# Self-attention with four of sixteen evacuations on ScalarE, register scales, one-input masked copies and unread products on TensorE

### What does this kernel compute?

```python
def _fq(x, delta, zp, n_bits):
    xi = _round_ste(x / delta) + zp
    xq = jnp.clip(xi, 0.0, 2.0 ** n_bits - 1.0)
    return (xq - zp) * delta
...
def _attn(x, ctx, wq, wk, wv, wo, bo, dq, dk, dv, dw):
    ...
    sim = jnp.einsum('bhid,bhjd->bhij', _fq(q, dq, 128.0, 8), _fq(k, dk, 128.0, 8)) * SCALE
    attn = jax.nn.softmax(sim, axis=-1)
    out = jnp.einsum('bhij,bhjd->bhid', _fq(attn, dw, 0.0, 8), _fq(v, dv, 128.0, 8))
    out = out.transpose(0, 2, 1, 3).reshape(b, n, D)
    return out @ wo + bo
...
h1 = _ln(x, ln1_g, ln1_b)
x = _attn(h1, h1, a1_wq, a1_wk, a1_wv, a1_wo, a1_bo, d_q1, d_k1, d_v1, d_w1) + x
```

### What was edited?

- Heads 3 and 7 of each half (4 of 16) are evacuated by ScalarE as max(0, 1279 - x), which is 255 minus the clipped weight. TensorE adds a product of a tile of -255 with the values, so that these heads come out negated, and their rows of the output weights are negated once ahead.
- ScalarE takes the scale of the scores from a register, not from a tile.
- GpSimd's masked copy of a pair of heads, one two-input instruction, becomes two instructions with one input and a per-partition scalar; its loop over tiles is unrolled.
- TensorE makes two products of 256 columns after the values of each head but the last, whose result nothing reads.
- VectorE's three steps of statistics go to three heads, with semaphores in place of drains.

```diff
+IDLE = 2
+EVA = (3, 7)
...
+        def evacuations(h):
+            on_act = h % HH in EVA
+            own = [u for u in range(H) if (u % HH in EVA) == on_act]
+            return "sa_pta" if on_act else "sa_pt", own.index(h), len(own)
...
             def sa_mask(t, pair):
-                h, half = 2 * pair, 2 * pair // HH
-                g.tensor_tensor(QM[:, h:h + 2, :], QT1[:, half, bass.ds(t * P, P)].unsqueeze(1).broadcast_to((P, 2, P)),
-                                head_of16[:, h % HH:h % HH + 2].unsqueeze(2).broadcast_to((P, 2, P)), ALU.mult).then_inc(signal("sa_qm"), 1)
+                for h in (2 * pair, 2 * pair + 1):
+                    mm = g.tensor_scalar(QM[:, h, :], QT1[:, h // HH, t * P:(t + 1) * P], head_of[:, h % HH:h % HH + 1], 1.0, ALU.mult, ALU.mult)
+                mm.then_inc(signal("sa_qm"), 1)
...
-            with pool.Fori(1, T - 1) as t:
-                sa_tile(t, False)
-            sa_tile(T - 1, True)
+            for t in range(1, T):
+                sa_tile(t, t == T - 1)
...
+            def sa_evacuated(t, h):
+                if h < 0:
+                    t, h = t - 1, h + H
+                if isinstance(t, int) and t < 0:
+                    return
+                name, before, of = evacuations(h)
+                pe.wait_ge(signal(name), t * of + before + 1)
+
             def sa_transposes(t, h):
                 k = t * H + h
                 pe.wait_ge(signal("sa_rn"), k + 1)
-                if not (isinstance(t, int) and k < 2):
-                    pe.wait_ge(signal("sa_pt"), k - 1)
+                sa_evacuated(t, h - 2)
...
             def sa_values(b, t, h):
-                pe.wait_ge(signal("sa_pt"), t * H + h + 1)
+                sa_evacuated(t, h)
                 if h == 0:
                     pe.wait_ge(signal("sa_on"), t)
+                on_act = h % HH in EVA
                 for c in range(TB):
-                    mm = pe.matmul(MP[:, 0, h * HD:(h + 1) * HD], PT[:, h % 2, c * P:(c + 1) * P],
-                                   V1[:, b * TB + c, h * HD:(h + 1) * HD], start=c == 0, stop=c == TB - 1)
+                    v = V1[:, b * TB + c, h * HD:(h + 1) * HD]
+                    mm = pe.matmul(MP[:, 0, h * HD:(h + 1) * HD], PT[:, h % 2, c * P:(c + 1) * P], v, start=c == 0,
+                                   stop=c == TB - 1 and not on_act)
+                    if on_act:
+                        mm = pe.matmul(MP[:, 0, h * HD:(h + 1) * HD], neg255[:], v, start=False, stop=c == TB - 1)
                 mm.then_inc(signal("sa_pv"), 1)
+                if h < H - 1:
+                    for c in range(IDLE):
+                        pe.matmul(MP[:, 0, D:2 * D], ident16b[:], KT1[:, 0, 0:D], start=True, stop=True, skip_group_check=True)
...
+            sim_reg = act.alloc_register("sim_scale_bits")
+            act.reg_load(sim_reg, sim_scale[0:1, 0:1].bitcast(I32))
...
-                s.activation(nms[:, i:i + 1], nmx[:, i:i + 1], ACT.Copy, scale=sim_scale[:, 0:1]).then_inc(signal("sa_nms"), 1)
+                s.activation(nms[:, i:i + 1], nmx[:, i:i + 1], ACT.Copy, scale=sim_reg).then_inc(signal("sa_nms"), 1)
...
-                s.activation(EX[:, h % SAB, :], SP[:, 2 * (h % 2):2 * (h % 2) + 2, :].rearrange("p a n -> p (a n)"), ACT.Exp,
-                             bias=nms[:, h % 2:h % 2 + 1], scale=sim_scale[:, 0:1],
+                s.activation(EX[:, h % SAB, :], SP[:, 2 * i:2 * i + 2, :].rearrange("p a n -> p (a n)"), ACT.Exp,
+                             bias=nms[:, i:i + 1], scale=sim_reg,
...
+            def sa_evacuate(t, h):
...
+                s.activation(PT[:, h % 2, :], TP16[h % 2], ACT.Relu, scale=-1.0, bias=cst1279[:]).then_inc(signal("sa_pta"), 1)
...
                     sa_exponentials(t, h)
+                    sa_evacuate(t, h - 3)
...
+            v.tensor_scalar(W["L3_xattn_a1_wo"][:], W["L3_xattn_a1_wo"][:], wo_sign[:], None, ALU.mult).then_inc(signal("wo_sign"), 1)
...
             def sa_evacuate(t, h):
                 k = t * H + h
+                if h % HH in EVA:
+                    return
...
-            def sa_statistics(t, i):
-                statistics(t, i, 1)
+            def sa_statistics(t, step):
+                if step == 0:
+                    v.bn_stats(bst[:, 0, :], row(X, t)).then_inc(signal("sa_bst"), 1)
+                elif step == 1:
+                    v.bn_aggr(mvt[:, 0, :], bst[:, 0, :]).then_inc(signal("sa_mvt"), 1)
+                else:
+                    v.tensor_copy(row(mv[1], t), mvt[:, 0, :]).then_inc(signal("mv1"), 1)
...
                 for h in range(H):
+                    if h > 12 and not first:
+                        dve.wait_ge(signal(("sa_x", "sa_bst", "sa_mvt")[h - 13]), t)
                     sa_max(t, h)
...
-                        if h == 14:
-                            sa_statistics(t - 1, 0)
+                        if h > 12:
+                            sa_statistics(t - 1, h - 13)
```

More of the change, by code:

```diff
@@ L100, in program @@
         ident16 = sb("ident16", [P, P], F16)
+        ident16b = sb("ident16b", [P, P], BF16)
         head_of = sb("head_of", [P, HH])
@@ L103, in program @@
         parity = sb("parity", [P, 2])
+        wo_sign = sb("wo_sign", [P, 1])
+        neg255 = sb("neg255", [P, P], BF16)
+        cst1279 = sb("cst1279", [P, 1])
         cst = sb("cst", [P, T + 1])
@@ L301, in values_in @@
                 else:
-                    sp.wait_ge(signal("cst"), 5)
+                    sp.wait_ge(signal("cst"), 7)
                 for b in range(B):
@@ L374, in _ @@
             g.memset(ones16[:], 1.0).then_inc(signal("cst"), 1)
+            g.memset(neg255[:], -255.0).then_inc(signal("cst"), 1)
+            g.memset(cst1279[:], HROUND + 255.0).then_inc(signal("cst"), 1)
             g.memset(VH[:], 0.0).then_inc(signal("cst"), 1)
             g.memset(vmask[:], 1.0).then_inc(signal("cst"), 1)
-            pool.wait_ge(signal("cst"), 5)
+            pool.wait_ge(signal("cst"), 7)
             pool.wait_ge(signal("css"), B)
@@ L815, in _ @@
             pe.wait_ge(signal("a_q"), 6 * NCH)
+            pe.wait_ge(signal("wo_sign"), 1)
             def sa_scores(b, t, h):
@@ L931, in _ @@
                 s.activation(cnT[:, k, :], MP[:, 1, k * B * M:(k + 1) * B * M], ACT.Copy, scale=col("L0_xattn_g_c", k)).then_inc(signal("cT"), 1)
-            act.wait_ge(signal("cst"), 5)
+            act.wait_ge(signal("cst"), 7)
             def evacuate_keys(i):
@@ L1103, in _ @@
             act_chunks(qkv_chunk)
+            act.wait_ge(signal("keep_r"), 1)
+            sim_reg = act.alloc_register("sim_scale_bits")
+            act.reg_load(sim_reg, sim_scale[0:1, 0:1].bitcast(I32))
             def sa_exponentials(t, h):
@@ L1111, in sa_exponentials @@
                     act.wait_ge(signal("sa_rn"), k - SAB + 1)
-                s.activation(EX[:, h % SAB, :], SP[:, 2 * (h % 2):2 * (h % 2) + 2, :].rearrange("p a n -> p (a n)"), ACT.Exp,
-                             bias=nms[:, h % 2:h % 2 + 1], scale=sim_scale[:, 0:1],
+                s.activation(EX[:, h % SAB, :], SP[:, 2 * i:2 * i + 2, :].rearrange("p a n -> p (a n)"), ACT.Exp,
+                             bias=nms[:, i:i + 1], scale=sim_reg,
                              accum_out=rsum[:, h % SAB:h % SAB + 1]).then_inc(signal("sa_exp"), 1)
+            def sa_evacuate(t, h):
+                if h < 0:
+                    t, h = t - 1, h + H
+                if isinstance(t, int) and t < 0 or h % HH not in EVA:
+                    return
+                k = t * H + h
+                act.wait_ge(signal("sa_tp"), k + 1)
+                if not (isinstance(t, int) and k < 2):
+                    act.wait_ge(signal("sa_pv"), k - 1)
+                s.activation(PT[:, h % 2, :], TP16[h % 2], ACT.Relu, scale=-1.0, bias=cst1279[:]).then_inc(signal("sa_pta"), 1)
             def sa_output(t):
@@ L1127, in _ @@
                 sa_exponentials(0, h)
+                sa_evacuate(0, h - 3)
             with act.Fori(1, T) as t:
@@ L1134, in _ @@
                     sa_exponentials(t, h)
+                    sa_evacuate(t, h - 3)
+            for h in range(H - 3, H):
+                sa_evacuate(T - 1, h)
             sa_output(T - 1)
@@ L1164, in _ @@
             link(v.tensor_copy(head_of16[:], head_of[:]))
+            dve.wait_ge(signal("ident"), 2)
+            link(v.tensor_copy(ident16b[:], ident16[:]))
+            link(v.tensor_copy(wo_sign[:], head_of[:, EVA[0]:EVA[0] + 1]))
+            for h in EVA[1:]:
+                link(v.tensor_tensor(wo_sign[:], wo_sign[:], head_of[:, h:h + 1], ALU.add))
+            link(v.tensor_scalar(wo_sign[:], wo_sign[:], -2.0, 1.0, ALU.mult, ALU.add))
             link(v.tensor_reduce(parity[:], head_of[:].rearrange("p (i e) -> p e i", e=2), AX, ALU.add))
@@ L1448, in _ @@
             dve_chunks(qkv_chunk)
+            dve.wait_ge(s_in["w3"], 16 * len(WEIGHTS[13:]))
```

(5 more changed lines are left out.)

### What did one profiled run look like?

The page is one execution under the profiler, slowest core; times in us unless marked ns, Lnnn a source line. Parts: engine busy times, 40 slices in busy tenths (PEclk is TensorE's granted clock), DMA queues, the critical chain, the costliest instruction groups (busy, mean ns, idle before and its releaser), DMA issues.

```text
span 1368.3 us, 25348 instructions
## 1 busy us (share of the span) xinstructions
PE 1052.5 (77%) x8952; PEld 718.6 (53%) x9039; DVE 983.6 (72%) x1479; ACT 752.9 (55%) x1384; POOL 653.0 (48%) x822
## 2 busy tenths in 40 slices
PE   4788878888999996767766776767664566599998
PEld 3566655555666654545544554545553344455665
DVE  2868999999122347999999999999993898522211
ACT  2456666655322247888888888888882454311111
POOL 2344443545000007888888888888872455400000
PEclk7899999999999998998999999999995577799999
DMA  7700001100000100000000000000000000000000
GB/s 188 177 5 1 1 22 62 47 1 2 0 0 0 62 0 1 2 0 0 0 0 0 0 1 0 0 0 0 0 0 1 0 1 1 1 0 16 16 16 15
DMA packets 37930, 21.99 MB, mean 16 GB/s; under 512 B 22059, under 2 KB 36333, under 8 KB 37613
## 3 DMA queue, kind: packets, MB, share of 16 engines
q1 hardware_dynamic: 37869, 21.14, 5.8%
HBM read 16.31 MB, written 4.83 MB: 15 GB/s over the span
## 4 chain that ended last, share of the span: by engine, by line
PE 38%; DVE 27%; issue 19%; ACT 6%; POOL 5%; POOLq 3%; DMA 1%; SPq 1%; DVEq 0%; ACTq 0%
DVE nmx L1453 11%; PE MP L754 8%; PE SP L905 8%; PE SP L824 5%; PE SP L775 4%; DVE mx L1237 3%; DVE sm L1254 3%; DVE ET L1465 3%; POOLq L423 2%; PE SP L803 2%; ACT nms L1108 2%; ACT hT L1112 2%; DVE X L1281 2%; PE MP L689 1%; DVE X L1276 1%
## 5 line engine op out<-in xcount | busy, mean ns | idle before, releaser
L1453 DVE TENSOR_REDUCE nmx<-SP 128x1 f32<-128x1024 f32 x256 | 311.8, 1218 | 15.5 <-PE SP L824 14.8
L1112 ACT ACTIVATE hT<-SP,nms,sim_scale 128x1024 f32<-128x1024 f32 x256 | 308.4, 1205 | 12.0
L503 POOL TENSOR_SCALAR E<-hT,rfac 128x1024 f16<-128x1024 f32 x256 | 287.3, 1122 | 43.4 <-issue 43.0
L824 PE MATMUL SP<-kq,ET 128*128 128x512 bf16 x425 | 147.4, 414 | 121.8 <-ACT hT L1112 115.3
L834 PEld LDWEIGHTS TP<-ident,E 128*128 128x128 f16 x2048 | 143.0, 105 | 89.0 <-POOL E L503 49.3
L834 PE MATMUL TP<-ident,E 128*128 128x128 f16 x2048 | 171.8, 232 | 8.7 <-POOL E L503 7.8
L1465 DVE TENSOR_SCALAR ET<-TP 128x1024 bf16<-128x1024 f16 x256 | 173.9, 680 | 2.1 <-PE TP L834 1.5
L1021 ACT ACTIVATE ET<-TP 128x512 f32<-128x512 f32 (+3 forms) x192 | 95.4, 525 | 102.2 <-PE TP L656 101.6
L421 POOL TENSOR_TENSOR E<-E,rec 128x1232 f32<-128x1232 f32 x32 | 72.7, 2273 | 119.7 <-DVE rec L1259 84.7
L1108 ACT ACTIVATE nms<-nmx,sim_scale 128x1 f32<-128x1 f32 x256 | 75.5, 295 | 85.1 <-DVE nmx L1453 84.3
L1237 DVE TENSOR_REDUCE mx<-SP 128x16 f32<-128x1232 f32 x64 | 91.4, 1428 | 42.3 <-PE SP L637 32.0
(11 more groups left out here) (211 smaller groups left out, 1971.2 us busy)
## 6 DMA issues: line engine op xcount, KB each, us to landing
X<-in_x SPq DMA_DIRECT2D x4, 512.0 KB, 7.6
big<-in_L_xattn_W SPq DMA_DIRECT2D x2, 1024.0 KB, 9.8
scratch<-AT SPq DMA_DIRECT2D x4, 512.0 KB, 2.7
A<-scratch SPq DMA_DIRECT2D x2, 1024.0 KB, 5.5
big<-in_L_xattn_ff_w SPq DMA_DIRECT2D x1, 2048.0 KB, 8.0
out<-X SPq DMA_DIRECT2D x4, 512.0 KB, 2.9
w_L_xattn_ff_w<-in_L_xattn_ff_w SPq DMA_DIRECT2D x1, 1024.0 KB, 7.5
hT<-in_L_xattn_Wk SPq DMA_DIRECT2D x3, 256.0 KB, 6.6
```

The source lines that it names most:

```text
L503: g.tensor_scalar(RN[:, i, :], EX[:, i, :], rfac[:, i:i + 1], HROUND, ALU.mult, ALU.add).then_inc(signal("sa_rn"), 1)
L824: mm = pe.matmul(SP[:, 2 * (h % 2) + c, :], QM[:, h, :], KT1[:, h // HH, b * S + c * 512:b * S + (c + 1) * 512], start=True, stop=True)
L1112: s.activation(EX[:, h % SAB, :], SP[:, 2 * (h % 2):2 * (h % 2) + 2, :].rearrange("p a n -> p (a n)"), ACT.Exp, bias=nms[:, h % 2:h % 2 + ...
L1453: v.tensor_reduce(nmx[:, h % 2:h % 2 + 1], SP[:, 2 * (h % 2):2 * (h % 2) + 2, :].rearrange("p a n -> p (a n)"), AX, ALU.max, negate=True). ...
```

### How fast was the old version?

| what | value |
|---|---|
| time, median of 3 runs | 1371.68 us (1369.45 to 1374.27) |
| profiled execution, its own time | 1369.98 us |
| profiled execution, span | 1368.3 us |
| busy, share of the span | TensorE 77%, VectorE 72%, ScalarE 55%, GpSimd 48% |
| mean granted TensorE clock | 0.919 of full |

### Did it help?

Slower: a run takes 6.4% more time than it did.

The changed kernel takes 1459.61 us (1458.26 to 1462.44) against 1372.61 us beside it: 1.064 times the kernel before, with a 95% interval of 1.0621 to 1.066. From the start of the first exponential of self-attention to the start of the last, the trace before has 506.4 us and the trace after 596.0 us. These 89.6 us are nearly the whole loss (the two profiled spans differ by 90.7 us); a tile, a sixteenth of each of these times, grows from 31.7 to 37.3 us.

What follows compares the result with a forecast made beforehand. VectorE was taken to bound self-attention at 31.3 us a tile; relieved to 28.4, with GpSimd limiting near 29.5 and ScalarE about 28.5, a tile takes 29.9 us. Sixteen tiles save 22 us: 1349 us, range 1331 to 1367.

Steps and rivals of the forecast that it cites:

- TensorE's clock might rise from 0.95: On TensorE in self-attention: the granted clock of 0.95 may rise, with no size given for the gain.
- The step that failed: Self-attention tile: three engines within a microsecond and ScalarE in order give 29.9 us a tile, 1.4 us less.
- the exponential: On ScalarE: with register scales it falls from 1205 to about 1120 ns.
- the small product: On ScalarE: with register scales it falls from 295 to about 210 ns.
- the evacuation at 1.1 us: On ScalarE: each moved evacuation of 1024 columns near 1.1 us, adding 4.5 us a tile.
- VectorE was to need 28.4 us a tile: VectorE, from 31.3 us a tile: evacuations save about 2.6 us, drains around the statistics about 0.3 us.
- ScalarE's sum: ScalarE, 82% busy before: plus 4.5 us, minus 2.7 us a tile, to about 28.5 us.
- The named rival: Evacuation before the next exponential, scores can't absorb it, scales save nothing: ScalarE over 32 us a tile, 1385 us; slower 0.13.
- The unread products: On TensorE, 69% busy: some 0.25 us a head added, mostly in gaps where it waits for the exponential.
- the copies at 0.2 to 0.3 us each: On GpSimd: a pair's 0.61 us copy becomes two short instructions of 0.2 to 0.3 us, by estimate.
- the next limit: GpSimd in the self-attention loop: stays near 29.5 us a tile and becomes the limit.
- the forecast gain: Self-attention loop: 1.4 us less a tile, 22 us over 16 tiles; chance of faster 0.79.

### Why was the prediction wrong?

**The main cause.** The kernel became 6.4% slower because the moved evacuation closes a chain through the order of two engines. ScalarE evacuates a head only after the exponential three heads on. TensorE, four heads on, has the product with that head's values in front of the next scores. TensorE therefore stood 1.95 us on average before each of the 64 heads that ScalarE evacuates (124.7 us), while the bank for the next scores was already free; the scores came late, and VectorE's maximum waited 118.1 us for them, where it had waited 14.8 us. With all 16 evacuations put back on VectorE and the rest of the change kept, the kernel took 1363.26 us. With the values taken one head later in TensorE's order and nothing else changed, the kernel took 1371.09 us, the time of before. With the four evacuations alone added to the kernel before, it took 1448.3 us. On the order, the Trainium skill, "PSUM — Partial Sum Buffer", section "Engine vs sequencer instructions", says that matmuls start and complete in program order; this trace agrees, with scores whose bank was free at 702.96 us issued at 704.77 us, behind a product that waited 2.29 us.

**The second part is the clock.** The prediction thought that TensorE's clock might rise from 0.95. Behind 46 of the 63 pauses of 1.5 us or more the granted clock fell to 0.50, 1.2 GHz, for 3 to 4 us, and over the window from 700 to 800 us it was 0.87 against 0.95 before. At half clock TensorE itself sets the pace: behind one pause it was busy for 4 us without a gap, and a pair of scores took 1.06 us, not 0.60. With 14 unread products in each pause the clock held at 1.00 and the kernel took 1428.55 us, 31 us less than the change; the kernel with the values one head later, its clock 1.00 too, took 57 us less again. So of 87 us about 31 are the clock and 57 the late scores. In the self-attention loop, the mean time from the start of one exponential to the next shows both:

| from head to head (mean of 16 tiles) | before | after | pause filled | values one head later |
|---|---|---|---|---|
| 6 to 7 (evacuation in front) | 1.80 us | 2.33 us | 2.33 us | 2.33 us |
| 7 to 8 (scores late) | 1.84 us | 2.73 us | 2.69 us | 1.58 us |
| 8 to 9 (no evacuation) | 1.79 us | 2.28 us | 1.79 us | 1.86 us |
| 9 to 10 (no evacuation) | 1.88 us | 2.61 us | 1.79 us | 2.13 us |

Filling gives back the heads that have no evacuation, which is the clock; the reordering gives back the late scores as well.

**The step that failed.** The prediction, 1349 us (1331 to 1367), added up each engine's work for a tile, found three engines near 29 us, GpSimd fullest at 29.5, and allowed 0.4 us more for their waits on each other: 29.9 us a tile. The tile took 37.3 us. TensorE's wait for the evacuation on ScalarE, 124.7 us over the 16 tiles, was put at nothing, and so was what it delays and what it does to the clock. Most of the sizes were right: the exponential was forecast at 1120 ns and is 1114, the small product at 210 and is 202, the evacuation at 1.1 us and is 1.105. VectorE was to need 28.4 us a tile and is busy 28.6 (76.7% of 37.3 us). ScalarE's sum was a microsecond too high: 82% of 31.3 us, plus 4.5, minus 2.7, is 27.5 us, not 28.5, and it is busy 26.7 (71.7% of 37.3 us); that didn't decide anything. The Trainium skill, "ScalarE: Activation LUTs", section "What ACT_TABLE_LOAD costs", gives about 93 ns for each pointer operand; these traces agree, 91 ns on the exponential and 93 on the small product. What was missing was the question of who waits for the moved instruction. VectorE used to have it done in time (TensorE waited 16.0 us for it in the whole execution); on ScalarE it sits behind an exponential that ends just when TensorE wants to go on.

**The named rival.** The prediction held against itself that the evacuation sits in front of the next exponential, and gave it 1385 us, if register scales saved nothing. They saved what was forecast, and the time still went to 1460 us. The evacuation does lengthen its head by 0.53 us (2.33 against 1.80 us), but with the values one head later, where only this is left, the next head makes up half of it (1.58 against 1.84 us). The rival looked at ScalarE's load as well, not at TensorE's order.

**The unread products.** The prediction put them mostly in TensorE's gaps. Without them the change takes 1447.79 us, 12 us less: at half clock, and between the late values and the next scores (704.53 to 704.77 us), they don't lie in gaps.

**GpSimd.** The prediction estimated the copies at 0.2 to 0.3 us each, and GpSimd was to be the next limit. A copy of 128 columns takes 375 ns, two of them more than the 614 ns of the two-input one. Yet, with the values one head later, putting the two-input copy back changed nothing (1372.0 against 1371.09 us): GpSimd's load wasn't the limit there.

**Where the forecast gain went.** With all evacuations left on VectorE, the rest of the change takes 1363.26 us, 0.9944 of before. With the evacuations on ScalarE and the pause removed it takes 1371.09 us. So relieving VectorE, from which most of the 22 us were expected, gave nothing even then: VectorE's busy time falls from 96.7 to 90.5 us in 100, and the tile stays at 31.6 us. The intervals of these two kernels show where it goes. The four heads with an evacuation in front of them take about 2.3 us each, and with the head behind each of them 15.4 us a tile against 14.9 with all evacuations on VectorE; the other eight heads take 16.4 in both. VectorE's reciprocal, which needs the exponential's row sum, now waits for ScalarE over the span (first line, values one head later; second line, all evacuations on VectorE):

```profile
DVE rrec L1513 <- ACT hT L1144: 23.9, 74, 1.7
```

```profile
DVE rrec L1510 <- ACT hT L1144: 2.6, 3, 1.7
```

That ScalarE's order, with the evacuation in front of an exponential, uses up the gain is argued from this. No run shows it, and what exactly holds the tile there stays open.

### What carries over to other kernels?

Before moving an instruction to a less busy engine, look at what stands in front of it in that engine's order, and at what its consumer has behind it in its own order; a busy share says nothing of either. If the consumer feeds the bottleneck with its next instruction, give the moved result one more step of distance. As here, a pause on TensorE is paid twice where the clock falls behind it, so a trace should be read for the granted clock after each new wait.

### What did the runs show of the hardware that was not expected?

Pauses of about 2 us on TensorE, one in some 9 us, took the granted clock to 0.50 for 3 to 4 us behind 46 of the 63 that were 1.5 us or longer, and not behind the other 17, though two unread products a head ran between them; 14 more products inside each pause, up to 1.69 us of work, kept it at 1.00 and gained 31 us. On GpSimd a one-input copy of 128 bfloat16 columns with a per-partition scalar took 375 ns, two of them 750, against 614 ns for one two-input copy of 256, so splitting it cost time.
